# Router gates in another order: bias added on TensorE, the expert chosen from the logits beside the exponentials, the gate as one over the sum

## The chip, the cores and the metric

The kernel runs on the eight NeuronCores of one Trainium2 chip, the same program on all of them with other inputs. The time of a run is that of the slowest core, in microseconds on the device. Three runs of the kernel before gave 219.17, 219.9 and 220.52 us; the median is 219.9 us. The profile is of one further execution, 220.29 us, taken on its slowest core.

## The reference, cut to what matters

A hybrid block of four parts on two batches of 1024 tokens of 128 features: differential attention, a mixture of experts, linear attention with its own feed-forward, and the mixture of experts again, each on the normalised residual. The mixture of experts is the part that the change touches:

```python
logits = xt @ router_w + router_b          # 128 features, 8 experts
probs = jax.nn.softmax(logits, axis=-1)
gate = jnp.max(probs, axis=-1)
idx = jnp.argmax(probs, axis=-1)           # the first of equal ones
out_all = jnp.einsum('th,ehd->ted', xt, expert_w) + expert_b[None, :, :]
e_out = jnp.take_along_axis(out_all, idx[:, None, None], axis=1)[:, 0, :]
y = gate[:, None] * e_out
```

One expert per token counts. The kernel computes all eight and weighs them with a row of eight numbers, seven of them zero and one the gate. The gate is the largest probability: exp(0) over the sum of exp(logit - largest logit).

## The kernel before, in words

**Who does what.** Four cores share a batch. Each holds all eight tiles of 128 tokens of its batch in `X`, computes the attention for them, runs the first mixture of experts on all eight, and from the linear attention on it is responsible for two tiles (its own), for which it runs the second mixture. Nothing is exchanged between cores.

**How the work is ordered.** Every engine has its own list of instructions, written out by hand, and the lists meet at semaphores. The attention part is driven by the string `ISSUE` at the top, one letter a piece of work: A a group of scores for the maxima, T the maxima's transpose, B a score item for the exponentials, P an output product, H a head's products, and near its end D, W, N, X, R, C: heads transposed, projected, tokens normalised, transposed (X), the router (R), the choice (C). Each engine walks through the same string and does its share. `RING_AT` numbers the pieces that use the two PSUM buffers of a ring; TensorE's `buffer` waits until VectorE has read the piece two before. Behind the string each engine has a plain list of calls.

**Three places have a router.** (0, 0): six tiles of the first mixture, in the string (`BPPBRBPPCPPPPH` is its last part: R stands between two score items, C two output products later). (0, 1): the core's own two tiles, in the plain list, among the experts of the first mixture and the first pairs of the linear attention. (1, 0): the two tiles of the second mixture, at the very end.

**The router's work at each place.** TensorE, `head_router` (line 1045): for each tile one fp32 matmul, the transposed tokens `FXT` as weights (128 x 128), the router's matrix `rw` (128 x 8) as the moving operand, into one PSUM bank; then `lg` is signalled. VectorE, `logits` (line 1408): add the bias `rb` while copying to `LG`, largest value, subtract, signal `sub`. ScalarE, `gate_exp` (line 782): `LE` = exp(`LG`), signal `exp`. VectorE, `choose` (line 1420): sum of the exponentials, their maximum, reciprocal, a mask of the places where the maximum is reached, times `rev` (8, 7, ..., 1: the first of equal ones wins), maximum of that, mask of it, and the product with the gate into `WG`, signal `w`. `fence` makes VectorE wait for its own instruction. In the list of place (0, 1) the calls `combine(0, 5)` and `stats_pair(2)` stand between `logits` and `choose`.

**What reads WG.** ScalarE's `weigh` (line 831) scales the eight expert outputs of a tile from PSUM, one instruction for each, and VectorE's `combine` (line 1493) adds the eight up and into `X`. For tile 7 of the first mixture and the first tile of the second, VectorE's `mix` (line 1504) does both. TensorE's `experts` (line 1066) adds two banks of 128 x 512 fp32 for each tile to `biases`, two bf16 matmuls with three rows of ones as weights that put the expert biases there.

**Other names.** `maskT` is a 128 x 128 triangle of ones whose row 0 is all ones. `s_w2` counts twelve weight loads from SyncE's queue, `s_cst` three steps of POOL's constants, the third of which is `rev`. TensorE waits for both behind the string: for `s_w2` before `biases(0, 0)`, for `s_cst` a few calls later.

Of the kernel before, what the change touches and what calls it, by code (L numbers as in the profile page):

```python
# [204 lines left out]
def hybrid_kernel(nc, x_d, pick_d, wqT_d, wkT_d, wvT_d, woT_d, lam_d, bwq_d, bwk_d, bwv_d, bwo_d, omT_d,  # L205
                  w1_d, b1_d, w2_d, b2_d, gam_d, bet_d, rw_d, rb_d, ew_d, eb_d, out_d):
    ctx = ExitStack()
    with ctx:
        def sb(name, shape, dt=fp32):
            return ctx.enter_context(nc.sbuf_tensor(name, shape, dt))  # L210
# [55 lines left out]
        def view(big, at, shape):  # L266
# [37 lines left out]
        MX = sb("MX", [P, 5, NG, OWN0])  # L304
        WG = sb("WG", [P, NG, OWN0, NE])
# [85 lines left out]
            "var", "rstd", "xn", "xt", "xte", "lg", "sub", "exp", "w", "e", "m", "sum", "x")) for k in range(2)]  # L391
# [498 lines left out]
        def _(pe):  # L890
# [154 lines left out]
            def head_router(k, g, bank):  # L1045
# [5 lines left out]
                for j, t in enumerate(MOE[k][g]):  # L1051
                    last = pe.matmul(ps[:, bank, j * NE:(j + 1) * NE], FXT[:, t * P:(t + 1) * P],
                                     rw[:, :], start=True, stop=True)
# [20 lines left out]
            for kind, n in ORDER:  # L1074
# [16 lines left out]
                if kind == "R":  # L1091
                    pe.wait_ge(s_rw, 16)
                    head_router(0, 0, buffer("R", 0))
# [172 lines left out]
        def _(dve):  # L1266
# [141 lines left out]
            def logits(k, g, bank, read, count):  # L1408
# [4 lines left out]
                lg = LG[:, g, 0:gt, :]  # L1413
                dve.tensor_tensor(lg, src, rb[:, :].rearrange("p (o e) -> p o e", o=1).broadcast_to([P, gt, NE]),
                                  ALU.add).then_inc(read, 1)
                dve.wait_ge(read, count)
                fence(dve.tensor_reduce(MX[:, 0, g, 0:gt], lg, AX.X, ALU.max))
                dve.tensor_tensor(lg, lg, b4(MX[:, 0, g, 0:gt], gt), ALU.subtract).then_inc(f["sub"], 1)

            def choose(k, g):  # L1420

                f, gt = ffn[k], len(MOE[k][g])
                lg, le = LG[:, g, 0:gt, :], LE[:, g, 0:gt, :]
                mx = [MX[:, n, g, 0:gt] for n in range(5)]
                dve.wait_ge(f["exp"], g + 1)
                dve.tensor_reduce(mx[1], le, AX.X, ALU.add)
                fence(dve.tensor_reduce(mx[2], le, AX.X, ALU.max))
                dve.reciprocal(mx[3], mx[1])
                fence(dve.tensor_tensor(lg, le, b4(mx[2], gt), ALU.is_ge))
                dve.tensor_tensor(mx[3], mx[3], mx[2], ALU.mult)  # L1430
                fence(dve.tensor_tensor(lg, lg, rev[:, :].rearrange("p (o e) -> p o e", o=1).broadcast_to([P, gt, NE]),
                                        ALU.mult))
                fence(dve.tensor_reduce(mx[4], lg, AX.X, ALU.max))
                fence(dve.tensor_tensor(lg, lg, b4(mx[4], gt), ALU.is_equal))
# [266 lines left out]
```

## Time and profile before

| | |
|---|---|
| median of three runs | 219.9 us (219.17 to 220.52) |
| profiled execution | 220.29 us, span 218.3 us on core 6 |
| spans of the cores | 212.8 to 218.3 us |
| TensorE matmuls busy | 184.9 us, 85% |
| TensorE weight loads busy | 100.8 us, 46% |
| VectorE busy | 162.7 us, 75% |
| ScalarE busy | 129.5 us, 59% |
| POOL busy | 95.0 us, 44% |
| chain that ended last, by engine | PE 45%, DVE 31%, ACT 8%, POOL 6%, issue 5%, DMA 3% |

The profile is that of the slowest core. PE stands for TensorE's matmuls and PEld for its weight loads, which can run beside a matmul; DVE is VectorE, ACT ScalarE. The chain is followed back from the last instruction, at each step to what released it, and its shares are of the span. Busy shares are averages over stages with different limits, so they say little about one place: there the chain, and the idle time ahead of an instruction with the name of what ended it, are to be read. The end of a matmul is modelled; the starts are recorded.

### The profile page before, as it was taken

The page shows a single profiled execution, that of the slowest core. Times are in us where ns is not written, and L with a number is a line of the kernel's source. Part 1 is how long each engine was busy: PE and PEld are TensorE (multiplying, and loading weights), DVE is VectorE, ACT ScalarE, POOL GpSimd, SP SyncE. Part 2 cuts the span into 40 slices and gives each one's busy share as a digit, 9 for nine tenths or more (in the row PEclk, how much of TensorE's full clock was granted, in tenths as well). Part 3 has the DMA queues.
Part 4 walks back from the last instruction along what each step waited for, and adds up shares of the span by engine and source line. Part 5 has one row for each costly group of instructions (what it writes and reads, how often), then busy time and mean ns, then how long its engine had stood idle before and what let it go on. Part 6 is the DMA issues. An engine that isn't in the chain of part 4 may idle for free.

```text
span 218.3 us, 4836 instructions; the slowest of 8 cores (212.8 to 218.3 us)
## 1 busy us (share of the span) xinstructions
PE 184.9 (85%) x1763; PEld 100.8 (46%) x1767; DVE 162.7 (75%) x371; ACT 129.5 (59%) x321; POOL 95.0 (44%) x234
## 2 busy tenths in 40 slices
PE   7576969799899899799999999799999599777980
PEld 7434324335434345344444453553455288663640
DVE  3859777899998997989898964747998752343265
ACT  5047200866875788787979879638886625511323
POOL 7649543844486844643464516171253121001100
PEclk9969555999999999999999999999999967999998
DMA  4005891000221300000000000000000000000000
GB/s 131 18 12 150 201 203 33 6 0 5 56 94 34 80 0 5 1 5 5 1 3 1 4 6 0 3 0 2 0 0 3 2 0 0 0 3 0 0 0 24
DMA packets 8414, 5.95 MB, mean 27 GB/s; under 512 B 2560, under 2 KB 7816, under 8 KB 8392
## 3 DMA queue, kind: packets, MB, share of 16 engines
q1 hardware_dynamic: 6232, 3.74, 6.9%
q10 hardware_dynamic: 1488, 1.05, 2.1%
q0 software_dynamic: 672, 0.86, 1.7%
q8 instruction: 14, 0.23, 0.4%
q14 instruction: 8, 0.07, 0.1%
HBM read 2.27 MB, written 0.13 MB: 11 GB/s over the span
## 4 chain that ended last, share of the span: by engine, by line
PE 45%; DVE 31%; ACT 8%; POOL 6%; issue 5%; DMA 3%; POOLq 0%; ACTq 0%; DVEq 0%
DVE NP L1338 12%; PE ps L991 8%; DVE NM L1338 6%; PE ps L943 6%; PE ps L970 5%; PE ps L1070 4%; PE ps L1140 3%; ACT arena L841 2%; ACT E L763 2%; DMA X<-x 2%; DVE arena L1285 2%; PE ps L1016 2%; DVE st L1277 2%; PE ps L1009 2%; ACT E L816 2%
## 5 line engine op out<-in xcount | busy, mean ns | idle before, releaser
L763 ACT ACTIVATE E<-ps 128x512 f32<-128x512 f32 (+2 forms) x160 | 80.0, 555 | 36.3 <-PE ps L970 34.6
L1338 DVE TENSOR_REDUCE NP<-ps 128x2 f32<-128x1024 f32 (+3 forms) x56 | 61.3, 1142 | 0.9 <-PE ps L950 0.5
L991 PE MATMUL ps<-E,Vu 128*32 128x256 f32 (+3 forms) x576 | 42.3, 388 | 0.0
L943 PE MATMUL ps<-Kop,Qop 64*128 64x512 bf16 (+3 forms) x192 | 32.4, 354 | 7.7 <-DVE NP L1338 3.1
L970 PE MATMUL ps<-Qop,Kop 64*128 64x256 bf16 (+3 forms) x288 | 29.9, 276 | 2.4 <-ACT E L763 1.9
L607 POOL TENSOR_SCALAR_AFFINE_SELECT E<-E 128x512 f32<-128x512 f32 x32 | 20.2, 635 | 19.6 <-ACT E L763 19.5
L1338 DVE TENSOR_REDUCE NM<-ps 128x2 f32<-128x1024 f32 (+3 forms) x24 | 24.1, 1044 | 4.5 <-PE ps L950 4.3
L841 ACT ACTIVATE arena<-ps,WG 128x128 f32<-128x128 f32 x64 | 17.7, 379 | 6.0 <-PE ps L1070 5.3
L943 PEld LDWEIGHTS ps<-Kop,Qop 64*128 64x128 bf16 x192 | 9.8, 96 | 21.9 <-issue 9.2
L1070 PE MATMUL ps<-ew,arena 128*128 128x512 f32 x40 | 19.9, 608 | 0.0
L991 PEld LDWEIGHTS ps<-E,Vu 128*32 128x32 f32 x576 | 13.2, 108 | 12.8 <-issue 6.1
L970 PEld LDWEIGHTS ps<-Qop,Kop 64*128 64x128 bf16 x288 | 10.1, 94 | 19.2 <-ACT E L763 13.1
L534 POOL TENSOR_SCALAR ve<-mv 128x2 f32<-128x2 f32 (+2 forms) x10 | 3.0, 298 | 35.9 <-DVE mv L1280 35.8
L650 POOL TENSOR_TENSOR arena<-arena,half_c 128x4 f32<-128x4 f32 (+1 forms) x12 | 14.7, 1226 | 2.1 <-DVE arena L1383 1.2
L950 PEld LDWEIGHTS ps<-tri_keys,tri_rows 64*128 64x128 bf16 x256 | 12.7, 105 | 4.9 <-issue 2.3
L950 PE MATMUL ps<-tri_keys,tri_rows 64*128 64x64 bf16 x256 | 14.6, 205 | 0.0
L1016 PE MATMUL ps<-Kop,identb 128*128 128x512 bf16 x27 | 10.3, 464 | 1.1 <-DVE NM L1338 0.8
L688 POOL TENSOR_SCALAR E<-E 128x256 f32<-128x256 f32 x7 | 3.2, 456 | 17.4 <-ACT E L816 17.1
L1009 PE MATMUL ps<-pick,arena 128*128 128x68 f32 x64 | 9.5, 281 | 0.6 <-DVE MT L1349 0.2
L1009 PEld LDWEIGHTS ps<-pick,arena 128*128 128x128 f32 x64 | 8.1, 191 | 3.5 <-DVE NP L1338 1.5
L535 POOL TENSOR_TENSOR rstd<-ve,half_c 128x2 f32<-128x2 f32 (+2 forms) x10 | 8.8, 879 | 0.8
L1070 PEld LDWEIGHTS ps<-ew,arena 128*128 128x128 f32 x40 | 6.7, 190 | 5.2 <-issue 5.0
(178 smaller groups left out, 281.1 us busy)
## 6 DMA issues: line engine op xcount, KB each, us to landing
Kop<-arena SPq DMA_DIRECT2D x12, 96.0 KB, 3.6
Qop<-arena POOLq DMA_DIRECT2D x6, 96.0 KB, 3.4
Qop<-arena ACTq DMA_DIRECT2D x6, 96.0 KB, 3.8
ew<-f_ew SPq DMA_DIRECT2D x1, 512.0 KB, 3.9
w<-b_w SPq DMA_DIRECT2D x2, 256.0 KB, 3.1
Kop<-arena SPq DMA_DIRECT2D x12, 32.0 KB, 2.6
X<-x SPq DMA_DIRECT2D x1, 256.0 KB, 4.8
X<-x ACTq DMA_DIRECT2D x1, 256.0 KB, 5.2
```

Of the source, the lines that this page charges most:

```text
L607: pool.affine_select(out=diag, in_=diag, compare_op=ALU.is_ge, fill=0.0, base=0, pattern=[[0, 2 * PAIR], [1, P]], channel_multiplier=-1).t ...
L650: pool.tensor_tensor(MI[:, k, 0:PAIR * tiles_in(k)], MV[:, k, 0:PAIR * tiles_in(k)], half_c[:, 0:PAIR * tiles_in(k)], ALU.pow).then_inc(s_ ...
L763: act.activation(dst, src.rearrange("p (x q) -> p x q", x=len(heads)), ACT.Exp, scale=SCORE_SCALE).then_inc(s_exp, 1)
L841: last = act.activation(EO[:, n % RING, e, :], ps[:, 2 * (n % RING) + b, e % EH * D:(e % EH + 1) * D], ACT.Copy, scale=WG[:, g, j, e:e + 1])
L943: last = pe.matmul(ps[:, first + h, j * width:(j + 1) * width], Qop[r, i // GT, PAIR * pair + x, i % GT * P:(i % GT + 1) * P], Kop[r, k0 / ...
L950: last = pe.matmul(ps[:, first + h, at:at + HALF], tri_rows[r, k, :], tri_keys[r, k, :], start=False, stop=k == 1)
L970: last = pe.matmul(ps[:, B_BANKS[(2 * m + h) % len(B_BANKS)], j * width:(j + 1) * width], Kop[r, kt // GT, PAIR * pair + x, kt % GT * P:(k ...
L991: last = pe.matmul(ps[col:col + 32, PV_BANK, c1 - width:c1], Vu[:, PAIR * STEPS[s][0] + x, kt, :], E[:, row % ESLOTS, 2 * x + h, c1 - widt ...
L1009: last = pe.matmul(ps[:, bank, q * 2 * PAIR * (VD + 1):(q + 1) * 2 * PAIR * (VD + 1)], OT[:, k % 2, c0 + q * P:c0 + (q + 1) * P], pick[:, ...
L1016: pe.matmul(ps[:, bank, :], identb[:, :], Kop[:, 0, 0, :], start=True, stop=True)
L1070: pe.matmul(ps[:, first + b, :], FXT[:, t * P:(t + 1) * P], ew[:, b * EH:(b + 1) * EH, :].rearrange("p e d -> p (e d)"), start=False, stop ...
L1338: dve.tensor_reduce(to[:, :, heads[0]:heads[-1] + 1, i - t0], ps[:, first:first + 2, 0:len(heads) * (k1 - k0)].rearrange("p h (x w) -> p h ...
```

## The change

TensorE adds the router's bias: for each tile a second fp32 matmul into the same columns, with row 0 of `maskT` (one row of 128 ones) as weights and one row of `rb` as the moving operand. VectorE no longer adds the bias or copies: it takes the maximum and subtracts straight from PSUM and signals `sub`; then, while ScalarE computes the exponentials, it forms the mask of the largest logits (difference at least 0, times `rev`, in one instruction) in a new tile `MK`, takes its maximum, and marks the chosen expert. The buffer is signalled as read with that mask instruction; in the plain list this is a semaphore `mk` of its own. Behind the exponentials are left: their sum, its reciprocal (the gate), and the product into `WG`. VectorE's instructions at each router are 8 instead of 12: 5 in `logits` (3 before), 3 in `choose` (9 before). TensorE waits for `s_w2` and `s_cst` before the first router.

```diff
@@ -302,6 +302,7 @@
         LG = sb("LG", [P, NG, OWN0, NE])
         LE = sb("LE", [P, NG, OWN0, NE])
         MX = sb("MX", [P, 5, NG, OWN0])
+        MK = sb("MK", [P, NG, OWN0, NE])
         WG = sb("WG", [P, NG, OWN0, NE])
 
 
@@ -388,7 +389,7 @@
         s_x1 = sem("residual_updated")
         s_mix = [sem(f"experts_mixed_{k}") for k in range(2)]
         ffn = [dict((n, sem(f"ffn{k}_{n}")) for n in (
-            "var", "rstd", "xn", "xt", "xte", "lg", "sub", "exp", "w", "e", "m", "sum", "x")) for k in range(2)]
+            "var", "rstd", "xn", "xt", "xte", "lg", "mk", "sub", "exp", "w", "e", "m", "sum", "x")) for k in range(2)]
         la = dict((n, sem(f"la_{n}")) for n in (
             "var", "rstd", "xn", "xt", "xte", "qk", "qke", "v", "ve", "vz", "nt", "nn", "pr", "rm",
             "ex", "kp", "ft", "fte", "at", "ate", "st", "ste", "o", "oe", "ot", "ote", "wo", "res",
@@ -1049,8 +1050,8 @@
                 else:
                     pe.wait_ge(ffn[k]["xte"], 1)
                 for j, t in enumerate(MOE[k][g]):
-                    last = pe.matmul(ps[:, bank, j * NE:(j + 1) * NE], FXT[:, t * P:(t + 1) * P],
-                                     rw[:, :], start=True, stop=True)
+                    pe.matmul(ps[:, bank, j * NE:(j + 1) * NE], FXT[:, t * P:(t + 1) * P], rw[:, :], start=True, stop=False)
+                    last = pe.matmul(ps[:, bank, j * NE:(j + 1) * NE], maskT[0:1, :], rb[0:1, :], start=False, stop=True)
                 last.then_inc(ffn[k]["lg"], 1)
 
             def biases(k, n):
@@ -1090,6 +1091,8 @@
                     head_x(0, 0, buffer("X", 0))
                 if kind == "R":
                     pe.wait_ge(s_rw, 16)
+                    pe.wait_ge(s_w2, 16 * 12)
+                    pe.wait_ge(s_cst, 3)
                     head_router(0, 0, buffer("R", 0))
             pe.wait_ge(s_w2, 16 * 12)
             pe.wait_ge(s_ebd, 48)
@@ -1410,29 +1413,26 @@
                 f, gt = ffn[k], len(MOE[k][g])
                 dve.wait_ge(f["lg"], g + 1)
                 src = ps[:, bank, 0:gt * NE].rearrange("p (t e) -> p t e", t=gt)
-                lg = LG[:, g, 0:gt, :]
-                dve.tensor_tensor(lg, src, rb[:, :].rearrange("p (o e) -> p o e", o=1).broadcast_to([P, gt, NE]),
-                                  ALU.add).then_inc(read, 1)
+                lg, mk = LG[:, g, 0:gt, :], MK[:, g, 0:gt, :]
+                top, first = MX[:, 0, g, 0:gt], MX[:, 1, g, 0:gt]
+                fence(dve.tensor_reduce(top, src, AX.X, ALU.max))
+                dve.tensor_tensor(lg, src, b4(top, gt), ALU.subtract).then_inc(f["sub"], 1)
+                dve.wait_ge(f["sub"], g + 1)
+                dve.scalar_tensor_tensor(out=mk, in0=lg, scalar=0.0, in1=rev[:, :].rearrange(
+                    "p (o e) -> p o e", o=1).broadcast_to([P, gt, NE]), op0=ALU.is_ge, op1=ALU.mult).then_inc(read, 1)
                 dve.wait_ge(read, count)
-                fence(dve.tensor_reduce(MX[:, 0, g, 0:gt], lg, AX.X, ALU.max))
-                dve.tensor_tensor(lg, lg, b4(MX[:, 0, g, 0:gt], gt), ALU.subtract).then_inc(f["sub"], 1)
+                fence(dve.tensor_reduce(first, mk, AX.X, ALU.max))
+                fence(dve.tensor_tensor(mk, mk, b4(first, gt), ALU.is_equal))
 
             def choose(k, g):
 
                 f, gt = ffn[k], len(MOE[k][g])
-                lg, le = LG[:, g, 0:gt, :], LE[:, g, 0:gt, :]
-                mx = [MX[:, n, g, 0:gt] for n in range(5)]
+                le, mk = LE[:, g, 0:gt, :], MK[:, g, 0:gt, :]
+                total, gate = MX[:, 2, g, 0:gt], MX[:, 3, g, 0:gt]
                 dve.wait_ge(f["exp"], g + 1)
-                dve.tensor_reduce(mx[1], le, AX.X, ALU.add)
-                fence(dve.tensor_reduce(mx[2], le, AX.X, ALU.max))
-                dve.reciprocal(mx[3], mx[1])
-                fence(dve.tensor_tensor(lg, le, b4(mx[2], gt), ALU.is_ge))
-                dve.tensor_tensor(mx[3], mx[3], mx[2], ALU.mult)
-                fence(dve.tensor_tensor(lg, lg, rev[:, :].rearrange("p (o e) -> p o e", o=1).broadcast_to([P, gt, NE]),
-                                        ALU.mult))
-                fence(dve.tensor_reduce(mx[4], lg, AX.X, ALU.max))
-                fence(dve.tensor_tensor(lg, lg, b4(mx[4], gt), ALU.is_equal))
-                dve.tensor_tensor(WG[:, g, 0:gt, :], lg, b4(mx[3], gt), ALU.mult).then_inc(f["w"], 1)
+                fence(dve.tensor_reduce(total, le, AX.X, ALU.add))
+                fence(dve.reciprocal(gate, total))
+                dve.tensor_tensor(WG[:, g, 0:gt, :], mk, b4(gate, gt), ALU.mult).then_inc(f["w"], 1)
 
             def b4(a, gt):
                 return a.rearrange("p (t o) -> p t o", o=1).broadcast_to([P, gt, NE])
@@ -1487,8 +1487,7 @@
                 sum_squares(k)
 
             def logits_plain(k, g):
-                chain[0] += 1
-                logits(k, g, ROUTER_BANK, s_dve, chain[0])
+                logits(k, g, ROUTER_BANK, ffn[k]["mk"], 1)
 
             def combine(k, n, done):
```

## Rows read from the trace of the kernel before

**Rows 1.** Spans and mean granted TensorE clock of cores 5 and 6.

```profile
core 5: 212.8 us, clock 0.971
core 6: 218.3 us, clock 0.934
```

**Rows 2.** Chain of waits, first router: start us, us, what.

```profile
140.71 1.44 PE ps L1052 x12
...
142.36 2.51 PE ps L991 x48
...
145.41 1.06 PE ps L1070 x2
...
149.45 2.18 ACT arena L841 x8
```

**Rows 3.** Line 1052: the weight loads in the whole span.

```profile
L1052 PEld LDWEIGHTS ps<-rw,arena x20: 186/192/193, 140.6 to 209.3; 128*128 128x128 f32 x20
```

**Rows 4.** Timeline, first router: start us, us, engine, line, operation [idle before, releaser].

```profile
140.63 1.41 PEld L1052 LDWEIGHTS ps<-rw,arena 128*128 128x128 f32 x12 [0.21 <-issue]
...
142.07 0.11 PEld L970 LDWEIGHTS ps<-Qop,Kop 64*128 64x128 bf16 x4
...
144.80 0.11 PEld L1064 LDWEIGHTS ps<-eb,ones 3*128 3x128 bf16 x2 [0.20 <-issue]
...
146.56 2.38 ACT L841 ACTIVATE arena<-ps,WG 128x128 f32<-128x128 f32 x8 [1.25 <-PE ps L1070]
```

**Rows 5.** Chain of waits around the second router.

```profile
163.70 1.14 ACT arena L841 x4
...
170.20 0.87 PE ps L1070 x2
```

**Rows 6.** Timeline, second router and what follows it.

```profile
164.12 0.52 PEld L1052 LDWEIGHTS ps<-rw,arena 128*128 128x128 f32 x4 [0.42 <-issue]
...
164.56 0.30 PEld L1070 LDWEIGHTS ps<-ew,arena 128*128 128x128 f32 x2
...
165.28 0.69 DVE L1498 TENSOR_TENSOR arena<-arena 128x512 f32<-128x512 f32 x1
...
165.98 0.20 PEld L893 LDWEIGHTS ps<-ident,arena 128*128 128x128 f32 x2 [1.12 <-issue]
...
169.51 2.17 ACT L841 ACTIVATE arena<-ps,WG 128x128 f32<-128x128 f32 x8 [0.59 <-DVE WG L1435]
...
171.18 0.35 DVE L1522 SCALAR_TENSOR_TENSOR X<-ps,WG,X 128x128 f32<-128x128 f32 x1 [1.11 <-PE ps L1070]
```

**Rows 7.** Timeline, third router up to the last sums.

```profile
208.98 0.52 PEld L1052 LDWEIGHTS ps<-rw,arena 128*128 128x128 f32 x4 [0.31 <-ACT arena L780]
...
209.42 0.30 PEld L1070 LDWEIGHTS ps<-ew,arena 128*128 128x128 f32 x2
...
209.63 0.18 DVE L1414 TENSOR_TENSOR LG<-ps,rb 128x16 f32<-128x16 f32 x1 [1.60 <-PE ps L1052]
...
210.04 0.17 DVE L1418 TENSOR_TENSOR LG<-LG,MX 128x16 f32<-128x16 f32 x1
...
210.50 0.17 DVE L1426 TENSOR_REDUCE MX<-LE 128x2 f32<-128x16 f32 x1 [0.28 <-ACT LE L785]
...
211.75 0.18 DVE L1435 TENSOR_TENSOR WG<-LG,MX 128x16 f32<-128x16 f32 x1
...
212.37 2.17 ACT L841 ACTIVATE arena<-ps,WG 128x128 f32<-128x128 f32 x8 [1.90 <-PE ps L1070]
...
214.57 0.69 DVE L1498 TENSOR_TENSOR arena<-arena 128x512 f32<-128x512 f32 x1
```

**Rows 8.** Busy time and granted clock by stage: us, PE, PEld, DVE, ACT, POOL, PEclk, DMA.

```profile
176.00:180.00 4.00, 4.00 (x17) 3.74 (x17) 1.91 (x9) 1.04 (x4) 0.89 (x2) 0.50 0.00 0
180.00:184.00 4.00, 4.00 (x20) 3.49 (x18) 1.01 (x3) 2.25 (x8) 0.81 (x2) 0.67 0.00 0
```

**Rows 9.** SyncE's queue: the last weight load.

```profile
71.37 0.43 SPq L480 DMA_DIRECT2D bet<-b_beta  x1
```

## The prediction

> **What bounds the kernel now.** I read the spans of the cores first: the time is that of the slowest, core 6 with 218.3 us, and all eight run the same program [rows 1]. The time of the profiled execution is 220.29 us, so 2.0 us lie around its span; the median of the three runs is 219.9 us, 0.4 us less. I make the sum against 220.29 us and take the 0.4 us off at the end.
>
> Next I read the chain of waits through the three places where a router runs (six tiles at 140.6 us, two at 164.1 us, two at 209.0 us), because it says at each whether TensorE or the vector work that the change shortens sets the end. At the first router the chain is TensorE without a break: the router's 12 matmuls are themselves a link of 1.44 us, then come 48 matmuls of attention outputs, the first experts, and only at 149.45 us does it leave for ScalarE's weighting [rows 2]. At the second the link ahead is ScalarE (163.70 us), and TensorE has the chain again up to the experts at 170.20 us [rows 5]. At the third the router's matmuls are a link and the experts the next; ScalarE's eight weightings at 212.37 us waited for the experts [rows 7]. Nowhere is the chain that makes the gate a link: at the first place ScalarE's weighting at 146.56 us waited 1.25 us for the experts [rows 4], and at the third it waited 1.90 us for them, while WG was written at 211.75 + 0.18 = 211.93 us, 0.44 us before it began [rows 7].
>
> **The change part by part.**
>
> TensorE gets a second matmul for each tile: 10 tiles, 6 + 2 + 2. One fp32 matmul of this line is two passes, each with its own weight load (20 loads for 10 tiles) [rows 3]. What is the price of a pass? The first load of the last router starts at 208.98 us and the first load of the experts behind its four at 209.42 us: 0.44 / 4 = 0.11 us for a load and its 8 columns [rows 7]; the second router gives 164.56 - 164.12 = 0.44 us again [rows 6], and the first 142.07 - 140.63 = 1.44 us for 12, or 0.12 us with the change of shape at its end [rows 4]. The load is the cost: eight columns are next to nothing. The added pass loads one row of 128 columns instead of 128 rows of them, and the trace has no such load in fp32. From below, the nearest row is the 3-row load in bf16: two of 92 ns take 0.11 us together, so they start 0.02 us apart [rows 4]. From above, it is an experts' pair behind such a 3-row pair, 1.06 us against 0.87 us where none precedes, 0.10 us more for each of the two loads [rows 2, 5]: 0.21 us a pass. I take 0.11 us: the same type, the same 128 columns, the same instruction, and only the number of rows is different.
>
> The Trainium skill (TensorE: Matmul & The Clock Gate, "LDWEIGHTS (loading the stationary operand)") speaks against the change here: a load's time goes by its columns, not by its rows, about columns / 1.2 ns. No row shows it for one row in fp32; an estimate by that page is 107 ns a pass, and the sum below would be 1.7 us instead of 1.8 us.
>
> **First router.** 12 added passes x 0.11 = 1.3 us, all on the path: what follows on TensorE (a score item, six outputs, the first experts) is one link after the other [rows 2], and what ScalarE and POOL do there (exponentials and masks of that last score item) is started by TensorE and moves with it. **+1.3 us.**
>
> **Second router.** 4 x 0.11 = 0.44 us on TensorE. Behind it stand one bank of experts (two loads from 164.56 us, the second matmul takes the array for 0.43 us, so it is free at 164.56 + 0.87 = 165.43 us) and then a transpose whose load began at 165.98 us, held by ScalarE's exponentials [rows 6]. 0.55 us of cover against 0.44 us: **0**, and if the cover is gone, 0.44 us. On VectorE two more instructions come before combine(0, 5), which starts at 165.28 us: 0.44 + 2 x 0.20 = 0.85 us later. choose is then three instructions instead of nine: nine took 211.93 - 210.50 = 1.43 us at the last router, three take 0.6, so 0.8 us come back and the gate is ready when it was. The statistics of the third pair and POOL's root between them are 0.85 us later too, but the next thing on VectorE that is awaited, mix at 171.18 us, sat idle 1.11 us for the experts [rows 6]: covered. ScalarE's weighting at 169.51 us did wait 0.59 us for the gate [rows 6], the only place where one does; it is not on the chain.
>
> **Third router.** +4 x 0.11 = **+0.44 us** before the experts, which release ScalarE's weighting, which releases the last sums. The gate: before, 12 instructions from 209.63 to 211.93 us = 2.30 us with the exponential between. Two fenced ones start 0.41 us apart (209.63, 210.04), 0.20 us each [rows 7]. After: two before the exponential, three beside it (0.60 us, more than the 0.28 us that VectorE sits idle now for the exponential), three behind: 8 x 0.20 = 1.6 us, so 0.7 us less, minus the 0.44 us by which it starts later: WG at about 211.7 instead of 211.9 us. VectorE's mix of the first tile starts 0.2 us earlier. It gains nothing: the last tile's sums start at 214.57 us, right after ScalarE's last weighting [rows 7], and that is bound by the experts.
>
> The two waits that TensorE gets before the first router name things long there: the last weight load is issued at 71.37 us [rows 9], and the constants stand behind the same wait a few instructions later in the same queue as it is. **0.** The ring buffer of the first router is released after the third instruction (+0.4 us), but is not reused before the first biases at 144.80 us, behind the 48 matmuls [rows 4]. **0.**
>
> Sum: 1.3 + 0 + 0.44 = **+1.8 us**: 222.1 us on the profiled execution's scale, **221.7 us** against the median, 0.8% slower. By the bounds of a pass: with 0.02 us, 16 x 0.02 = 0.3 us, 220.2 us; with 0.21 us, 16 x 0.21 = 3.4 us, and 4 x 0.21 - 0.55 = 0.3 us at the second router, 223.6 us.
>
> **Rivals.** What can be told from no change is 1%, 2.2 us: under 217.7 or over 222.1 us.
>
> A. The one-row pass is nearly free. For it speaks the 0.02 us of the 3-row loads; against it that these are bf16, as are the quick loads of 64 rows, four in 0.11 us, so it looks like the type [rows 4]. 219.9 to 220.2 us. 7%.
>
> B. The second router is on the path after all: the 0.11 us of spare time on TensorE is small, and VectorE's 0.85 us may come through. 0.44 to 0.85 us more: 222.1 to 222.5 us. For: the thin cover. Against: both have idle time right behind. 18%.
>
> C. The alternation of 128 rows and one row exposes the loads: 223.6 us. For: the pair behind the 3-row loads. Against: in the router every load is exposed already, since 8 columns hide none. 10%.
>
> D. Not slower, by the clock. After the gap on TensorE between the experts (end at 171.07 us) and the transpose at 174.06 us, core 6's granted clock is 0.50 in 176 to 180 us and 0.67 in 180 to 184 us [rows 8], the lower of the two levels for 4 + 2.6 = 6.6 us, worth up to 3.3 us of a busy engine. Core 5 ran the same program with a mean of 0.971 against 0.934, and 5.5 us less [rows 1]. If the shift of 1.3 us ahead of the gap happened to keep the slow cores at the full level, the time would be 221.7 - 3.3 = 218.4 us; it decides from the point where it keeps over half of that, 219.9 us. Against: the gap keeps its length, and of eight cores one that falls is enough. 10%.
>
> **How the numbers follow.** The forecast has 55%, with 0.7 us to each side for the clock and the runs' own spread (219.17 to 220.52 us before). The predicted time is 221.7 us. The range 219.9 to 223.2 us takes in the forecast, B and the edge of A; left out are most of C and of D. Over 222.1 us lie C, most of B (13%) and three tenths of the forecast (17%): 40%. Under 217.7 us only a part of D, 3%. Within 1%: 57%.
>
> **What would show it.** The first router as a TensorE link of 24 matmuls and 2.7 to 2.9 us; the load spacing 0.11 us (0.02 us: A; 0.2 us: C). The second one with the experts' end later, but the transpose still released by ScalarE (by TensorE or a late mix: B). At the end 0.9 us from the first router load to the first experts' load, WG 1.6 us after the first vector instruction, ScalarE's weighting still waiting for the experts. The clock in the 10 us after the gap shows D. The forecast is wrong if TensorE's run at the first router is not the chain, or if the added 16 exposed passes come to much more or less than 1.8 us.

## The result, and the profile after

The changed kernel is slower: four executions took 225.31, 227.69, 236.2 and 239.27 us (median 231.94 us), the kernel before beside it 219.53 us. In each of the two longest ones four of the eight cores show a mean granted clock of 0.82 to 0.90 instead of 0.92 or more, as also happens to the kernel before now and then; the ratios and times below leave such executions out, and the ratio here, from the other two against the four before, is **1.034 (95% interval 1.018 to 1.049)**. The prediction was 221.7 us with a range to 223.2 us. The profiled execution took 227.69 us, 7.4 us more than the one before: span 225.7 us on core 1, the other cores 220.9 to 222.3 us.

The distances between a few points of TensorE's timeline say where the time went: the length of router 1 (from its first weight load to the first load behind it), from there to router 2, and so on. Each entry is the difference of two starts of weight loads on TensorE's timeline, in us; where the cores differ, the range over the eight.

| | before | changed |
|---|---|---|
| router 1, length | 1.44 | 3.79 to 4.71 |
| router 1's end to router 2 | 22.05 | 23.69 to 24.90 |
| router 2, length | 0.44 | 1.26 |
| router 2's end to router 3 | 42.4, 44.4 or 45.6 | 42.8 to 45.1 |
| router 3, length | 0.44 | 1.26 |
| router 3's end to the last instruction | 8.9 to 9.0 | 8.9 to 9.0, core 0 10.6 |

The first row is the surprise in TensorE's own work; the second is a stretch in which the change touches none of TensorE's instructions. In the fourth row the cores whose clock stays at 1.00 took 42.4 us before (three of eight) and would take 41.98 us now (e10 shows it), but none of the eight did. TensorE's weight loads at router 1 on core 1 (start in us, us, engine, line, operation; line 1053 is the router's matmul, 1054 the bias):

```profile
141.27 0.30 PEld L1053 LDWEIGHTS ps<-rw,arena 128*128 128x128 f32 x2 [0.21 <-issue]
141.59 0.29 PEld L1054 LDWEIGHTS ps<-rb,maskT 1*128 1x128 f32 x2
...
144.12 0.29 PEld L1054 LDWEIGHTS ps<-rb,maskT 1*128 1x128 f32 x2
144.43 0.41 PEld L1053 LDWEIGHTS ps<-rw,arena 128*128 128x128 f32 x2
144.86 0.50 PEld L1054 LDWEIGHTS ps<-rb,maskT 1*128 1x128 f32 x2
145.39 0.13 PEld L971 LDWEIGHTS ps<-Qop,Kop 64*128 64x128 bf16 x4
```

A pair of loads of one shape starts 0.32 us after the pair of the other shape, where [rows 4] had 0.24 us for two loads; a tile takes 0.63 instead of 0.24 us. From 144.43 us the pairs take 0.43 and 0.53 us. The granted clock says why (stretch, its length, busy time of PE, PEld, DVE, ACT, POOL, then the clock as a share of the full level, then DMA):

```profile
141.00:144.00 3.00, 3.00 (x26) 2.62 (x22) 0.26 (x2) 1.28 (x3) 1.25 (x3) 1.00 0.02 5
144.00:146.00 2.00, 2.00 (x16) 1.63 (x19) 0.43 (x3) 0.12 (x1) 0.00 (x0) 0.64 0.00 0
146.00:148.00 2.00, 2.00 (x24) 0.94 (x20) 1.20 (x6) 0.67 (x3) 1.23 (x3) 0.50 0.00 0
148.00:150.00 2.00, 2.00 (x27) 0.85 (x23) 0.00 (x0) 0.00 (x0) 1.75 (x4) 0.50 0.00 0
150.00:152.00 2.00, 2.00 (x15) 0.60 (x8) 0.00 (x0) 0.37 (x1) 0.64 (x2) 0.65 0.00 0
152.00:155.00 3.00, 3.00 (x12) 1.31 (x11) 1.33 (x6) 2.19 (x8) 0.37 (x1) 1.00 0.00 0
```

It is 0.50, the lower of TensorE's two levels (1.2 GHz), for 6.8 us in all on this core, and on five of the eight for 3.4 us. Before, it was 1.00 on all cores from 134 to 170 us. On core 6:

```profile
141.00:144.00 3.00, 3.00 (x47) 2.23 (x50) 1.50 (x9) 1.67 (x5) 1.55 (x4) 1.00 0.02 5
144.00:148.00 4.00, 4.00 (x33) 1.73 (x24) 1.80 (x10) 1.71 (x6) 2.89 (x6) 1.00 0.00 0
```

PE counts as busy all the time in both kernels, but the ends of matmuls are modelled, so this does not tell how much the engine computed. The chain of waits runs through this stretch, and the 48 matmuls that took 2.51 us behind router 1 in [rows 2] now take 4.85 us:

```profile
144.94 0.52 PE ps L1054 x2
145.46 0.33 PE ps L971 x4
145.79 4.85 PE ps L992 x48
...
155.60 2.19 ACT arena L842 x8
```

All eight cores lost the clock there; it cost 1.64 to 2.85 us of the way to router 2, and on cores 1, 5 and 7 also 0.3 to 0.9 us of router 1 itself. Router 2 and router 3, at the full clock, with what follows each:

```profile
170.28 0.30 PEld L1053 LDWEIGHTS ps<-rw,arena 128*128 128x128 f32 x2 [0.42 <-issue]
...
171.54 0.30 PEld L1071 LDWEIGHTS ps<-ew,arena 128*128 128x128 f32 x2
...
172.14 0.14 PEld L894 LDWEIGHTS ps<-ident,arena 128*128 128x128 f32 x1 [0.31 <-issue]
...
175.97 2.18 ACT L842 ACTIVATE arena<-ps,WG 128x128 f32<-128x128 f32 x8 [0.58 <-DVE WG L1435]
...
177.64 0.35 DVE L1521 SCALAR_TENSOR_TENSOR X<-ps,WG,X 128x128 f32<-128x128 f32 x1 [0.33 <-PE ps L1071]
```

```profile
215.45 0.30 PEld L1053 LDWEIGHTS ps<-rw,arena 128*128 128x128 f32 x2 [0.31 <-ACT arena L781]
...
216.71 0.30 PEld L1071 LDWEIGHTS ps<-ew,arena 128*128 128x128 f32 x2
...
216.82 0.17 DVE L1418 TENSOR_REDUCE MX<-ps 128x2 f32<-128x16 f32 x1 [2.32 <-PE ps L1054]
...
217.24 0.22 ACT L786 ACTIVATE LE<-LG 128x16 f32<-128x16 f32 x1 [1.84 <-DVE LG L1419]
...
218.27 0.17 DVE L1435 TENSOR_TENSOR WG<-MK,MX 128x16 f32<-128x16 f32 x1
...
219.65 2.18 ACT L842 ACTIVATE arena<-ps,WG 128x128 f32<-128x128 f32 x8 [2.20 <-PE ps L1071]
```

In the chain of waits the transposes behind router 2 were released by ScalarE before, and follow TensorE's own experts now (core 6 before, core 1 changed):

```profile
164.84 1.04 ACT E L816 x4
166.01 0.41 PE ps L893 x2
...
171.61 1.05 PE ps L1071 x2
172.67 0.22 PE ps L894 x2
```

VectorE's mix still waits for the experts (0.33 us idle instead of 1.11). At router 3 the gates are 218.44 - 216.82 = 1.62 us instead of 2.30 [rows 7], and ScalarE's weighting does not wait for them but 2.20 us for the experts, which begin 1.26 instead of 0.44 us behind the router's first load.

Core 1 against core 6 before: start of router 1 +0.64, router 1 +2.68, to router 2 +2.84, router 2 +0.82, to router 3 -0.51, router 3 +0.82, the end +0.03: 7.3 us, the difference of the spans (225.68 and 218.35 us).

### The profile page after: what moved, and what is told of

The parts are those of the page before. It is cut to its first block, busy times and chain, and to the rows that moved or that the text cites. A ratio compares the mean times of both kernels' runs of the same rounds, so it can differ in the third digit from the quotient of the medians.

```text
span 225.7 us, 4872 instructions; the slowest of 8 cores (220.9 to 225.7 us)
## 1 busy us (share of the span) xinstructions
PE 191.2 (85%) x1787; PEld 105.1 (47%) x1787; DVE 161.4 (72%) x359; ACT 129.6 (57%) x321; POOL 95.0 (42%) x234
## 4 chain that ended last, share of the span: by engine, by line
PE 47%; DVE 31%; ACT 7%; POOL 5%; issue 4%; DMA 4%; POOLq 0%; ACTq 0%; DVEq 0%
DVE NP L1341 12%; PE ps L992 9%; DVE NM L1341 6%; PE ps L944 5%; PE ps L971 5%; PE ps L1071 5%; PE ps L1143 3%; DMA X<-x 3%; ACT E L764 2%; PE ps L1017 2%; DVE arena L1288 2%; DVE st L1280 2%; ACT arena L842 2%; PE ps L1010 2%; PE ps L908 2%
## 5 line engine op out<-in xcount | busy, mean ns | idle before, releaser
L992 PE MATMUL ps<-E,Vu 128*32 128x256 f32 (+3 forms) x576 | 44.6, 408 | 0.0
L944 PE MATMUL ps<-Kop,Qop 64*128 64x512 bf16 (+3 forms) x192 | 31.8, 348 | 4.6 <-DVE NP L1341 3.1
L992 PEld LDWEIGHTS ps<-E,Vu 128*32 128x32 f32 x576 | 13.9, 113 | 14.4 <-issue 8.6
L1017 PE MATMUL ps<-Kop,identb 128*128 128x512 bf16 x31 | 11.2, 446 | 3.7 <-DVE NM L1341 2.0
L1288 DVE TENSOR_SCALAR arena<-X,mv,rstd 128x128 f32<-128x128 f32 x26 | 7.5, 348 | 2.6 <-POOL rstd L536 2.5
```

The lines of the kernel that those rows point to most:

```text
L944: last = pe.matmul(ps[:, first + h, j * width:(j + 1) * width], Qop[r, i // GT, PAIR * pair + x, i % GT * P:(i % GT + 1) * P], Kop[r, k0 / ...
L992: last = pe.matmul(ps[col:col + 32, PV_BANK, c1 - width:c1], Vu[:, PAIR * STEPS[s][0] + x, kt, :], E[:, row % ESLOTS, 2 * x + h, c1 - widt ...
L1017: pe.matmul(ps[:, bank, :], identb[:, :], Kop[:, 0, 0, :], start=True, stop=True)
```

## The experiments

Theory T: the whole loss is TensorE's second matmuls, by two mechanisms: (S) a weight load behind one of another shape starts 0.1 us later, and (L) the many short passes let the clock fall. Rivals: the new order of the gates costs by itself (G); one-row loads are dear as such (R); it is the second addition to the same columns (P); the clock falls by something else. "Cores that fell" counts the cores, of eight, with a granted clock under 1 at router 1 or between it and router 2 in the one traced execution; for e5 and e15 the trace is that of e15, and for e10 it is of its shortest execution, 223.56 us. The kernel before ran beside each of the four groups (e1 to e4, e5 to e8, e9 to e12, e13 to e15): medians 219.7, 219.7, 219.4 and 219.3 us. The time is a median; where only two executions count (changed, e2, e6, e7, e15), it or the two are given, and their ratios are the least certain.

| run | router 1, us | cores that fell | time, us | ratio (95%) |
|---|---|---|---|---|
| before | 1.44 | 0 | 219.5 | |
| changed | 3.8 to 4.7 | 8 | 225.3, 227.7 | 1.034 (1.018 to 1.049) |
| e1 gates alone | 1.44 | 0 | 220.13 | 1.005 (1.001 to 1.009) |
| e2 TensorE's bias alone | 3.8 to 5.0 | 7 | 226.23 | 1.030 of medians |
| e3 one bias matmul a router | 1.78 | 0 | 220.64 | 1.007 (1.004 to 1.010) |
| e4 bias weights of 128 rows | 2.77, one core 3.27 | 2 | 223.3 | 1.017 (1.011 to 1.023) |
| e5, e15 grouped by shape | 2.87 | 3 | 224.81, 224.94 | 1.025 (1.020 to 1.031) |
| e6 wide matmuls between tiles | 4.4 to 5.2 | 6 | 227.55 | 1.036 of medians |
| e7 router 1 in three parts | 3 parts of 1.26 at the full clock | 8 | 228.07 | 1.040 (1.033 to 1.047) |
| e8 before, later gap filled | 1.44 | 0 | 217.11 | 0.990 (0.987 to 0.993) |
| e9 changed, earlier gap filled | 3.8 to 4.2 | 7 | 226.47 | 1.033 (1.026 to 1.039) |
| e10 changed, later gap filled | 3.8 to 4.8 | 8 | 225.94 | 1.028 (1.020 to 1.037) |
| e11 changed, both filled | 3.8 to 5.0 | 8 | 224.54 | 1.024 (1.019 to 1.030) |
| e12 one bias matmul, early; later gap filled | 1.78 | 0 | 218.28 | 0.997 (0.994 to 1.000) |
| e13 bias at routers 2, 3; later gap filled | 1.44 | 0 | 218.89 | 0.999 (0.996 to 1.002) |
| e14 bias at router 1; later gap filled | 3.8 to 5.0 | 8 | 222.37 | 1.015 (1.008 to 1.023) |

**e1, the gates without TensorE's bias.**

```diff
-    fence(dve.tensor_reduce(top, src, AX.X, ALU.max))
-    dve.tensor_tensor(lg, src, b4(top, gt), ALU.subtract)
+    fence(dve.tensor_tensor(lg, src, rb(broadcast), ALU.add))
+    fence(dve.tensor_reduce(top, lg, AX.X, ALU.max))
+    dve.tensor_tensor(lg, lg, b4(top, gt), ALU.subtract)
```

(and `head_router` as before.)

> The changed kernel with the bias back on VectorE: TensorE's routers are those of before, VectorE adds the bias into LG and then does the gates in the new order (6 + 3 instructions). Theory T (all of the loss comes from TensorE's second matmuls): router 1 takes 1.44 us, routers 2 and 3 take 0.44 us, the granted clock is 1.00 from router 1 to router 2 on every core, 22.05 us between them; 219.0 to 220.2 us, ratio 0.995 to 1.005. Rival G (the new order of the gates costs by itself, since two or three more VectorE instructions now stand ahead of combine(0, 5)): the stretch from router 2 to router 3 is 0.5 us or more longer at the same clock, 220.5 to 222 us, ratio over 1.005.

220.13 us beside 219.7 us. The stretches are those of before to 0.02 us, 22.06 and 42.4 or 44.4 us. It also shows that a faster gate buys nothing at the end (core 4, router 3):

```profile
209.65 0.17 DVE L1416 TENSOR_TENSOR LG<-ps,rb 128x16 f32<-128x16 f32 x1 [1.60 <-PE ps L1053]
...
211.29 0.17 DVE L1434 TENSOR_TENSOR WG<-MK,MX 128x16 f32<-128x16 f32 x1
...
212.39 2.17 ACT L842 ACTIVATE arena<-ps,WG 128x128 f32<-128x128 f32 x8 [1.90 <-PE ps L1071]
```

WG is there at 211.46 us, 1.81 us after the first instruction of the gates instead of 2.30 us [rows 7], and ScalarE's weighting still begins only 0.93 us later, when the experts release it, 1.90 us idle as before. Rival G falls as the cause of the loss; the interval leaves it 0.1 to 0.9%, which no stretch of TensorE's timeline shows.

**e2, TensorE's bias with the old gates.**

```diff
-    dve.tensor_tensor(lg, src, rb(broadcast), ALU.add)
+    dve.tensor_copy(lg, src)
```

(and `head_router` as changed.)

> The kernel before with only TensorE's part of the change: the second matmul for each tile and the two waits; VectorE copies the logits to LG instead of adding the bias, and the gates are in the old order. Theory T: as the changed kernel: router 1 3.8 us or more, routers 2 and 3 1.26 us, a granted clock of 0.50 after router 1 on every core, 225 to 228 us, ratio 1.025 to 1.04. Rival G: part of the loss is gone, 221 to 223 us.

226.12 and 226.34 us, beside 225.31 and 227.69 us of the whole change: all of the loss is here. Routers 2 and 3 took 1.26 us. Seven cores fell at router 1, where I had expected all eight; core 2 kept 1.00 and took 22.05 us to router 2.

**e3, one bias matmul for each router.**

```diff
+    pe.matmul(ps[:, bank, 0:gt * NE], maskT[0:1, :], rb[0:1, :](broadcast to gt tiles), start=True, stop=False)
     for j, t in enumerate(MOE[k][g]):
-        pe.matmul(tile j, FXT[t], rw, start=True, stop=False)
-        last = pe.matmul(tile j, maskT[0:1, :], rb[0:1, :], start=False, stop=True)
+        last = pe.matmul(tile j, FXT[t], rw, start=False, stop=j == gt - 1)
```

> The changed kernel with one bias matmul for each router instead of one for each tile: it comes first, writes the bias to all columns at once (48, 16 and 16), and the tiles' matmuls add to it. Two added passes a router instead of 12, 4 and 4. Theory T: router 1 1.44 + 2 x 0.16 = 1.8 us, routers 2 and 3 0.44 + 0.3 = 0.75 us, the clock stays 1.00 after router 1; router 2 is covered, so 219.5 + 0.3 + 0.3 = 220.1 us, ratio 1.000 to 1.006. Rival N (any one-row work in the router, however little, lets the clock fall): 0.50 after router 1, 222 to 224 us.

220.64 us, no core fell. Rival N is out: a little one-row work does not bring the clock down.

**e4, the same passes with 128 rows.**

```diff
-    last = pe.matmul(tile j, maskT[0:1, :], rb[0:1, :], start=False, stop=True)
+    last = pe.matmul(tile j, top_row[:, :], rb[:, :], start=False, stop=True)   # row 0 ones, the rest 0
```

> The changed kernel with bias weights of 128 rows: a tile whose row 0 is ones and the rest zeros, against the 128 equal rows of the bias; as many passes, same sums, same order. Theory S (the dear thing is the switch between 128 rows and one row): every pass 0.12 us, router 1 2.9 us, routers 2 and 3 0.9 us. Theory P (the dear thing is that the second matmul adds to columns that the first has just written, or simply two matmuls a tile): 0.158 us a pass, router 1 3.8 us, the others 1.26 us. On the clock: theory L (it falls because the run of 8-column passes is long) 0.50 after router 1 here too, and 223 to 225 us under S, 225 to 228 us under P; theory M (it falls because of the one-row passes) 1.00 after router 1 and 221.3 to 221.8 us under S.

```profile
137.44 0.30 PEld L1056 LDWEIGHTS ps<-rw,arena 128*128 128x128 f32 x2 [0.21 <-issue]
137.66 0.30 PEld L1057 LDWEIGHTS ps<-rb,top_row 128*128 128x128 f32 x2
137.88 0.30 PEld L1056 LDWEIGHTS ps<-rw,arena 128*128 128x128 f32 x2
```

0.22 us a pair: 0.11 us a pass, whichever the matmul, so rival P falls and S stands. Router 1 took 2.77 us (3.27 us on core 1, where the clock fell within it), and on two cores (1 and 3) the clock fell: 24.75 and 23.74 us to router 2, the other six 22.05. So the one-row shape is not needed for the fall (M falls).

**e5 and e15, the passes grouped by shape.**

```diff
+    pe.matmul(ps[:, bank, 0:gt * NE], maskT[0:1, :], rb(broadcast), start=True, stop=False)
+    for j in range(1, gt):
+        pe.matmul(ps[:, bank + 1, j * NE:(j + 1) * NE], maskT[0:1, :], rb[0:1, :], start=True, stop=True)
+    for j, t in enumerate(MOE[k][g]):
+        last = pe.matmul(tile j, FXT[t], rw, start=False, stop=j == gt - 1)
```

(at router 1; the five matmuls into the second bank are read by nothing.)

> The changed kernel with router 1 in another order: twelve one-row passes first (the bias for all 48 columns at once, then five bias matmuls of 8 columns into the unused second bank of the buffer), then the twelve passes of 128 rows, which add to the first. As many passes of either kind, two switches of shape instead of twelve. Theory S (a load costs 0.11 us behind one of its own shape and 0.21 us behind one of the other): router 1 24 x 0.116 + 2 x 0.10 = 2.9 to 3.0 us. Rival R (one-row loads are dear whatever stands before them): 3.8 us. On the clock, theory L (it falls after a long run of 8-column passes, of whatever shape): 0.50 behind router 1 on some cores as with full rows, not on all; 222.5 to 225 us.

> The grouped order of router 1 once more (twelve one-row passes, then twelve of 128 rows), for a trace of an undisturbed execution: router 1 2.9 to 3.0 us at the full clock with 0.11 us between the starts of loads of the same shape. If what lets the clock fall is the time spent on short passes, some of the cores fall behind it and some not, as with full rows (two of eight at 2.78 us); if it is the one-row passes, all eight fall.

```profile
138.82 0.29 PEld L1054 LDWEIGHTS ps<-rb,maskT 1*128 1x128 f32 x2 [0.21 <-issue]
139.04 1.19 PEld L1057 LDWEIGHTS ps<-rb,maskT 1*128 1x128 f32 x10
140.25 1.42 PEld L1059 LDWEIGHTS ps<-rw,arena 128*128 128x128 f32 x12
141.69 0.11 PEld L971 LDWEIGHTS ps<-Qop,Kop 64*128 64x128 bf16 x4
```

Ten one-row passes from 139.04 to 140.25 us and twelve of 128 rows to 141.69 us are 0.12 us each, with the one switch at the end of either row; between loads of one shape it is 0.11 us, and all 24 took 2.87 us. One-row loads are no dearer (R falls); the switch is. Three cores fell (0, 2 and 4), five did not.

**e6, wide matmuls between the tiles; e7, router 1 in three parts.**

```diff
+    if k == 0 and g == 0 and j < len(MOE[k][g]) - 1:                  # e6
+        pe.matmul(ps[:, bank + 1, :], identb[:, :], Kop[:, 0, 0, :], start=True, stop=True)
```

```diff
-    head_router(0, 0, buffer("R", 0))                                 # e7
+    head_router(0, 0, router_bank, part 0)    # tiles 0, 1
+    ...  # score item
+    head_router(0, 0, router_bank, part 1)    # tiles 2, 3
+    ...  # two output products
+    head_router(0, 0, router_bank, part 2)    # tiles 4, 5
```

> The changed kernel with one bf16 matmul of 512 columns into the unused second bank of the buffer between the tiles of router 1, five in all; nothing reads them. Router 1 becomes 5 x 0.22 to 5 x 0.4 us longer, 4.9 to 5.8 us. Theory L (the clock falls because TensorE has nothing but 8-column passes for 3.8 us): 1.00 behind router 1 on every core, 22.05 us to router 2 instead of 23.7 to 24.9, and in sum 0.2 to 1.2 us less than the changed kernel, 224 to 226 us. Rival H (the clock falls by anything else that router 1 does, or by its length alone): 0.50 as before, 227 to 229 us.

> The changed kernel with router 1 in three parts of two tiles (8 passes, 1.26 us each): the second behind the next score item, the third behind the next two output products. The same 24 passes and switches. Theory L: no run of 8-column passes is longer than before's 1.44 us, so the granted clock stays 1.00 on every core; 3.8 us of router in all, about 24.4 us from the first part's end to router 2 less the two parts (22.05 in it); time 219.9 + 2.4 + 0.3 + 0.8 = 223.4 us (222.6 to 224.2). Rival H (the sum of the small passes in a few us counts, not their run): the clock falls as in the changed kernel, 225 to 228 us.

Here L as I had put it fell. The granted clock of core 2 with the router in three parts, whose runs of short passes are 1.26 us:

```profile
140.00:144.00 4.00, 4.00 (x40) 3.14 (x38) 0.22 (x1) 1.74 (x4) 2.55 (x6) 1.00 0.01 4
144.00:148.00 4.00, 4.00 (x33) 2.53 (x36) 1.64 (x8) 0.24 (x1) 2.17 (x5) 0.55 0.00 0
148.00:152.00 4.00, 4.00 (x20) 1.75 (x12) 0.00 (x0) 0.66 (x3) 0.00 (x0) 0.50 0.00 0
152.00:156.00 4.00, 4.00 (x7) 1.22 (x7) 2.18 (x8) 1.99 (x8) 1.01 (x1) 0.50 0.00 0
```

It fell on every core, and on this one for longer than in the changed kernel (13.6 us). With the wide matmuls it fell on six cores, where I had expected none; cores 1 and 3 kept it and had 22.05 us to router 2. So the fall needs neither the passes in one piece nor an absence of wide matmuls between them. But the three parts stand close: the score item between the first two takes 0.2 us and the two output products 1.0 us, so all 24 passes lie within some 5 us. What is left of L is that the number of cores that fall grows with the time on these passes at router 1: none of eight at 1.44 and 1.78 us, two and three at 2.77 and 2.87 us, seven or eight at 3.79 us. Parts further apart were not tried, and why a core falls or not at the same 24 passes stays open.

**e9 to e11, the waiting times of TensorE filled; e8, the kernel before with the later one.**

```diff
+    keep_busy(x_bank, 5)            # e9, e11: ahead of the transposes that lead to router 1
+    keep_busy(HT_BANK, 11)          # e8, e10 to e14: between experts(0, 7) and transpose_pair(2)
```

> The kernel before, with eleven bf16 matmuls of 512 columns (2.4 us) into a free bank in the gap of 3 us on TensorE between the experts of tile 7 and the transposes of the third pair, some 9 us after router 2; nothing reads them. The stretch from router 2 to router 3 was 42.4 us on the cores whose clock stayed 1.00 there and 44.4 to 45.6 us where it fell to 0.50. Theory K (the gap lets the clock fall, and TensorE's work of that stretch then takes longer): 1.00 from 170 to 190 us and 42.4 us on every core, 217.0 to 218.5 us, ratio 0.985 to 0.993. Rival Z (it falls all the same, since what follows the gap is weak too): no change, ratio 0.997 to 1.003.

> The changed kernel with five bf16 matmuls of 512 columns (1.1 us) in the 1.3 us in which TensorE waits for VectorE ahead of the transposes that lead to router 1; nothing reads them, and the waiting time hides them. Theory W (not the run of short passes alone lets the clock fall, but the whole weak stretch, from that wait to the end of router 1): the clock stays 1.00 or falls on fewer cores behind router 1, 22.05 us to router 2 there; 223 to 225 us. Rival H (router 1's passes alone let it fall): 0.50 on all cores, 23.7 us or more to router 2, 225.5 to 228 us as the changed kernel.

> The changed kernel with the eleven wide matmuls in the later gap of 3 us, as in the run on the kernel before. Theory K: the clock stays 1.00 from router 2 to router 3 (about 42.4 us on every core) and still falls behind router 1; 2.7 us less than the changed kernel's 226.5, so 223 to 225 us. Rival: as the changed kernel, 226 to 228 us.

> The changed kernel with both fillings. If both hold the clock, what is left against the kernel before with its later gap filled (217.1 us) is the change's own work at the full clock: 2.35 at router 1, about 0.3 at router 2, 0.8 at router 3: 217.1 + 3.45 = 220.6 us (219.9 to 221.5). If only the later one does (rival H): 223 to 225 us, as with that alone.

Core 0 with the later gap filled, against core 6 of the kernel before in the same stretches:

```profile
170.00:175.00 5.00, 4.39 (x25) 2.54 (x23) 4.79 (x16) 2.43 (x9) 1.09 (x2) 1.00 0.01 2
175.00:180.00 5.00, 4.10 (x28) 3.41 (x27) 2.50 (x11) 2.17 (x8) 0.99 (x3) 1.00 0.00 0
180.00:185.00 5.00, 4.47 (x31) 3.93 (x29) 2.11 (x7) 2.66 (x10) 0.71 (x2) 1.00 0.00 0
```

```profile
170.00:175.00 5.00, 2.32 (x7) 0.78 (x6) 3.75 (x13) 3.20 (x12) 0.89 (x2) 1.00 0.00 2
175.00:180.00 5.00, 4.94 (x21) 4.67 (x22) 2.88 (x12) 1.28 (x4) 1.10 (x3) 0.58 0.00 0
180.00:185.00 5.00, 4.56 (x24) 3.96 (x22) 1.01 (x3) 3.23 (x11) 0.81 (x2) 0.74 0.00 0
```

Theory K is shown: with 2.4 us of unread matmuls in that gap all eight cores kept 1.00 and took 42.4 us to router 3 (before, three did), and the time is 217.1 us, **1.0% under the kernel before** (0.987 to 0.993). In the changed kernel it did the same between routers 2 and 3 (41.98 us on every core), and the 48 cores of e8 and e10 to e14 all kept 1.00 there. Filling the earlier wait did not help, although no idle time was left in it (on core 1 five matmuls took 1.25 us): seven cores still fell in e9, eight in e11 (theory W falls). So e11 stayed at 224.54 us, 4 us above my sum for it. Its trace shows a third place: behind router 3 the experts of core 2 took 4.48 us, where the full clock gives 2.69 us. The first line is that of the kernel before, core 6:

```profile
209.59 2.69 PE ps L1070 x6
...
211.29 0.31 PE ps L1054 x2
211.61 4.48 PE ps L1071 x6
...
216.18 1.14 ACT arena L842 x4
```

Six cores of e11, four of e7, three of e10, two of e6 and one each of the changed kernel and e15 had 10.6 instead of 8.9 us behind router 3. None had where router 3 has four or six passes (before, e1, e3, e8, e12, e14), but none had in e2, e4, e9 and e13 either, which have eight.

**e13 and e14, the routers apart**, both with the later gap filled.

```diff
+    if (k, g) != (0, 0):            # e13; e14: == (0, 0)
         last = pe.matmul(tile j, maskT[0:1, :], rb[0:1, :], start=False, stop=True)
```

(VectorE adds the bias at the other routers, as in e1.)

> The changed kernel with the bias on VectorE at router 1 and on TensorE at routers 2 and 3 alone, and the later gap filled. Against 217.1 us for the kernel before with that gap filled: router 2 +0.37 us (0.82 longer, 0.45 of it covered), router 3 +0.82 us: 218.3 us if the clock holds behind router 3. Theory V (router 3's eight passes let the clock fall behind them on some cores, and the experts then take 1.7 us longer there): 218.5 to 220.2 us, and some cores with 10.6 us from router 3's end to the last instruction instead of 8.9. Router 1 itself: 1.44 us, 22.05 us to router 2, clock 1.00.

> The other part: TensorE adds the bias at router 1 alone, VectorE at routers 2 and 3, the later gap filled. 217.1 + 2.35 (24 passes with switches instead of 12) + 1.7 to 3.2 for the clock behind it = 221.2 to 222.7 us. 8.9 us behind router 3 on every core. If the parts add up, this and the other one's excess over 217.1 us give that of the changed kernel with the later gap filled, 7.8 us. If the clock did not fall: 219.5 us.

Against the 217.11 us of e8, routers 2 and 3 cost 1.8 us and router 1 5.3 us; together 7.0 of the 8.8 us by which e10 exceeds it. By the ratios, which take each group's own kernel before, it is 0.9 and 2.5 of 3.8 points, with intervals of 0.3 to 0.8 points to either side, so most of the loss is router 1's and the parts add up within the noise. For e13 I had expected 218.3 us; its trace has 1.42 us more than e8 from router 1 to the end of router 3, where I had 1.2, and the rest of its 1.8 us is not explained. In e13 no core lost the clock behind router 3 (8.9 to 9.0 us), in e10 three did, which may be a part of what is missing; this was not shown.

**e12, the change with less of its price**: the new gates, one bias matmul for each router, ahead of the wait for the tokens, and the later gap filled.

```diff
+pe.matmul(ps[:, bank, 0:gt * NE], maskT[0:1, :], rb[0:1, :](broadcast to gt tiles), start=True, stop=False)
 ...  # the wait for the transposed tokens
 for j, t in enumerate(MOE[k][g]):
-    pe.matmul(tile j, FXT[t], rw, start=True, stop=False)
-    last = pe.matmul(tile j, maskT[0:1, :], rb[0:1, :], start=False, stop=True)
+    last = pe.matmul(tile j, FXT[t], rw, start=False, stop=j == gt - 1)
```

> A version meant to keep the change and lose its price: the new gates, one bias matmul for each router ahead of the tiles' matmuls and, at routers 2 and 3, ahead of the wait for the transposed tokens (at router 3 TensorE idles 0.3 us there), and the later gap filled. Router 1 1.8 us (+0.35), router 3 0.2 us or less more, the clock 1.00 from router 1 to router 3 on every core: 217.1 + 0.5 = 217.6 us (216.9 to 218.3), ratio 0.987 to 0.995. If one-row passes near router 3 or 1 disturb the clock: 219 us or more.

218.28 us, 1.2 us above e8, 0.7 us above what I expected. The trace has +0.47 us from the start of router 1 to the end of router 2 and +0.40 us from there to the end of router 3, so putting the bias ahead of the wait hid nothing at router 3. Even with the filled gap it is not clearly faster than the kernel before (0.997), and e8 is the version to keep of all that ran.

## Why the prediction was wrong

**Where the end is set.** Right: the chain is TensorE's at routers 1 and 3, nowhere the gate's, and e1 and e2 divide the change so: the gates alone 1.005, the bias on TensorE alone all of the loss.

**The price of a pass**, 0.11 us. The pass itself was right, for one row too (e15: 0.11 us from one load to the next of its shape). Missed was the switch: a tile has two, each 0.10 us, so that a tile costs 0.39 us more and not 0.22 (a pass 0.158 us on average in the changed order). I had this as rival C and its row, the experts' loads behind the 3-row ones, 0.10 us dearer each [rows 2, 5], and set it aside because in the router "every load is exposed already". It was the wrong reading of that row: the extra comes on top of the exposure. C's size was nearly right as well: 0.21 us for each of a tile's two added passes, 0.42 us a tile, beside the 0.39 us measured, though the extra lies once ahead of the pair and once behind it.

The Trainium skill (TensorE: Matmul & The Clock Gate, "LDWEIGHTS (loading the stationary operand)") has a load's time go by its columns and not by its rows. The traces agree on the rows: a load of one row lasted 0.19 us in e15, one of 128 rows 0.19 us too [rows 3]. An estimate by that page for 128 columns, 107 ns, lies beside the 0.11 us between two starts of one shape, but not beside the length of a load nor the 0.21 us at a switch.

**Router 1**, +1.3 us. The term was mis-sized: +2.35 us at the full clock, all of it on the path, as said. And a term was missing altogether, 1.64 to 2.85 us on the way to router 2 and up to 0.9 us in router 1, because the clock fell where it had been 1.00. This is the step that failed. I had asked of the clock only whether the change might *keep* it in the later gap (rival D), not what twice as many of the engine's shortest passes, and more than twice the time on them, would do to it at the place of the change. All eight cores fell, and the experiments that take the short passes away (e1, e3) take the fall away. In the later gap it went against D as well: before, three cores kept the clock there, in the changed kernel none.

**Router 2**, 0. The cover was there, but thinner and against a larger term: 0.82 us more, 0.45 us covered (42.42 to 41.98 us at the full clock), +0.37 us left. VectorE's extra instructions were covered, as forecast.

**Router 3**, +0.44 us: the mechanism was right, the size 0.82 us. The gates' 1.6 us was right (1.62), and that it gains nothing.

**The waits** on the loads and constants: 0, right; no idle time stands ahead of router 1 that was not there before.

Sum: 2.35 + 0.37 + 0.82 = 3.5 us of work where I had 1.8, and 1.6 to 3.2 us of lost clock where I had nothing: 5.1 to 6.7 us, against the 5.8 and 8.2 us by which 225.31 and 227.69 us exceed 219.5 us. The 8.2 us is more than that sum: 0.64 us of it lie ahead of router 1, where the change does nothing, and 0.8 us is what separates the profiled execution before (220.29 us) from 219.5 us. Without the lost clock the time would have been some 223.0 us, at the range's end and beside C's 223.6; no step of mine reached the rest.

## What to carry to other kernels

Moving a small addition from VectorE to an engine that holds the chain is a loss by its own length, however idle that engine's arithmetic looks: count its weight loads, and count the changes of shape between them, or do it once for all tiles (e3: a sixth of the added passes, +0.35 us instead of +2.35 at router 1). Ahead of adding short passes to TensorE, read the granted clock around the place and ask what TensorE does in those microseconds, not only whether it is busy. Where the trace shows a gap behind which the clock is at the lower level, matmuls that nobody reads, ended just before the wait does, were worth 1% here. The kernel before has such matmuls already (`keep_busy`, at its start and ahead of router 3, for instance), but none in this gap.

## What the runs showed of the hardware that I had not expected

A weight load behind one of another row count (128 and 1, fp32) started 0.21 us after it, behind one of its own row count 0.11 us (141.59 - 141.38 and 141.38 - 141.27 us on core 1 of the changed kernel), in both directions, although the loads of one row and of 128 last the same 0.19 us.

The granted clock went to 0.50 with no idle time of TensorE in the profile at that place, after 24 passes of 8 columns each. With 24 alternating passes (3.79 us at the full clock) it fell on 46 of 48 cores (changed, e2, e9, e10, e11, e14), with 24 in 2.8 to 2.9 us on 5 of 16 (e4, e15), and with 12 or 14 in 1.4 to 1.8 us on none of 48 (before, e1, e3, e8, e12, e13). Breaking them into three groups within 5 us did not keep it up on any core, and five 512-column matmuls between them kept it up on two. What precisely the chip looks at was not settled by these runs.
